# Gated cross-attention and a routed LoRA MLP on one core: decay exps with a bias, M one body earlier, a shorter LoRA chain

### Which function is being tuned?

```python
# attention, per head (q is the normalized x, k = v = ctx)
log_D = where(ltr, fg_mat[1:, 1:], -inf) + ig^T          # 128 x 128
D = exp(log_D - log_D.max(-1))
C = (q @ k^T) / sqrt(dh) * D
h = C / (max(|C.sum(-1)|, exp(-max)) + EPS) @ v;  hn = (h - mean) * rsqrt(var + EPS) * ln_scale
x = x + tanh(g_xattn) * hn
# MLP, for each of the two experts a token is sent to
u1 = n(x) @ A1^T;  w_topk, idx = top_k(softmax(n(x) @ W_r^T + b_r), 2)
for k in (0, 1):
    oh = one_hot(idx[:, k])
    hdn = gelu(n(x) @ W1^T + b1 + (u1 * oh) @ B1 * 2)
    z2 = (hdn @ A2^T) * oh
    res += w_topk[:, k] * (hdn @ W2^T + b2 + z2 @ B2 * 2)
x = x + tanh(g_ffn) * res
```

### What does the change do?

Five things are changed:

- GpSimd's subtraction `acol - M` is dropped. ScalarE takes `exp(-M + acol)` with the column of `acol` as the bias, head by head: 8 instructions of 128x128 in place of one of 128x1024. The broadcast of M lands in two halves with a semaphore each. The exps of the first half, and that of `em`, move from step 2 to step 0; the mask of the first half follows them on GpSimd.
- M, `FM` and `acol` are made at step 7 of the body that makes the gates (for `p`), not at step 0 of the next one.
- The second LoRA chain on VectorE has six operations in place of eight, in another order of arithmetic.
- The router's tail (four small operations behind GpSimd's power) moves from step 0 to step 2.
- The residual copy `xres` comes by a transfer of its own, not by a GpSimd copy of `xin`. One of the router's mask products covers both experts.

```diff
@@ ScalarE
             def decays(m, j0):
+                half = m_bc[j0 // 2]
+                act.wait_ge(half.sem, half.at(m, 16))
+                if j0 == 0:
+                    act.wait_ge(mx_d.sem, mx_d.at(m, 4))
                 for j in (j0, j0 + 1):
-                    act.wait_ge(arg_g.sem, arg_g.at(m, j + 1))
-                    act.activation(unit(j), unit(j), ACT.Exp).then_inc(dec_a.sem, 1)
+                    for h in range(8):
+                        d = unit(j)[:, h, :]
+                        last = act.activation(d, d, ACT.Exp, bias=acol[:, 8 * j + h:8 * j + h + 1], scale=-1.0)
+                    last.then_inc(dec_a.sem, 1)
...
                     if i == 0:
                         if ok(u_):
                             gelu(u_, NS - 1, True)
                             hi(u_, NS - 1)
+                        if ok(m):
...
+                            act.activation(em[:, :], FM[:, :], ACT.Exp, scale=-1.0).then_inc(em_a.sem, 1)
+                            decays(m, 0)
                         if ok(t):
                             act.wait_ge(z_p.sem, z_p.at(t, 1))
...
-                    if i == 2 and ok(m):
-                        decays(m, 0)
                     if i >= 1 and ok(t):
                         hi(t, i - 1)
                     if i == 2 and ok(m):
-                        act.activation(em[:, :], FM[:, :], ACT.Exp, scale=-1.0).then_inc(em_a.sem, 1)
                         decays(m, 2)
@@ GpSimd
-                    pool.tensor_copy(xres[:, :, :], xin[:, :, :]).then_inc(cp_x.sem, 1)
...
-                    for j in range(4):
-                        d = unit(j)
-                        pool.tensor_tensor(d, a_of(j), d, ALU.subtract).then_inc(arg_g.sem, 1)
+                    causal(m, 0)
...
+                    causal(m, 2)
@@ VectorE, step 1: the second LoRA chain
-                        ts(uv[:, 2:4], uu[:, :, 1, :], 1.0 / WS, None, ALU.mult)
-                        stt(uv[:, 0:2], uu[:, :, 0, :], 1.0 / WS, uv[:, 2:4], ALU.mult, ALU.add)
-                        tt(uv[:, 0], uv[:, 0], uv[:, 1], ALU.subtract)
-                        tt(uv[:, 2], uv[:, 1], bce[1], ALU.mult)
-                        tt(uv[:, 3], uv[:, 0], bce[0], ALU.mult)
-                        tt(uv[:, 1], uv[:, 2], uv[:, 3], ALU.add)
-                        dve.tensor_copy(z2sp[:, :, 0, :], uv[:, 1])
-                        tt(z2sp[:, :, 1, :], uv[:, 1], z2sp[:, :, 0, :], ALU.subtract)
+                        dve.tensor_copy(uv[:, 2:4], uu[:, :, 0, :])
+                        tt(uv[:, 2:4], uu[:, :, 1, :], uv[:, 2:4], ALU.add)
+                        stt(uv[:, 0:2], uv[:, 2:4], 1.0 / WS, masks, ALU.mult, ALU.mult)
+                        tt(uv[:, 2], uv[:, 0], uv[:, 1], ALU.add)
+                        dve.tensor_copy(z2sp[:, :, 0, :], uv[:, 2])
+                        tt(z2sp[:, :, 1, :], uv[:, 2], z2sp[:, :, 0, :], ALU.subtract)
@@ VectorE: the router's tail, and M
                     if i == 2 and ok(t):
+                        router(t, True)
                         dve.tensor_copy(rtk[:, :], rt[:, :]).then_inc(xo_d.sem, 1)
...
+                    if i == 7 and ok(p):
+                        dve.wait_ge(lf_p.sem, lf_p.at(p, 1))
+                        ... aT, MT, FM, acol of p, as before at step 0 for m
...
                     if i == 0:
                         if ok(u_):
                             combine(u_, NS - 1)
-                        if ok(m):
-                            ... aT, MT, FM, acol of m
                         if ok(t):
                             router(t, False)
-                            router(t, True)
@@ TensorE: the four gate products that M is made from move from step 0 (for m) to step 7 (for p)
@@ SP: M to DRAM and back for p at the end of the body, in two halves; xres loaded for m
+                    sp.dma_start(xres[:, :, :], x_d[m]).then_inc(ld_r.sem, 16)
```

More of the change, by code:

```diff
@@ L135, in flamingo_kernel @@
         rtk = sb("rtk", [P, 2 + 4 * NE])
-        ohd = sb("ohd", [P, 2, NE])
+        ohs = sb("ohs", [P, 2, NE])
         c2 = sb("c2", [P, 2])
@@ L159, in flamingo_kernel @@
         ld_c = cnt("ld_c", 0)
-        ld_x, ld_k, ld_v = cnt("ld_x", 16), cnt("ld_k", 16), cnt("ld_v", 16)
+        ld_x, ld_k, ld_v, ld_r = cnt("ld_x", 16), cnt("ld_k", 16), cnt("ld_v", 16), cnt("ld_r", 16)
         ld_w = [cnt(f"ld_w{i}", 0) for i in range(SB)]
         w_hi, w_lo = cnt("w_hi", 0), cnt("w_lo", 0)
-        m_wr, m_bc, st_o = cnt("m_wr", 16), cnt("m_bc", 16), cnt("st_o", 16)
+        m_wr, st_o = cnt("m_wr", 16), cnt("st_o", 16)
+        m_bc = [cnt(f"m_bc{b}", 16) for b in range(2)]
         passed = cnt("passed", 0)
         c_pool, c_dve, c_act = cnt("c_pool", 0), cnt("c_dve", 0), cnt("c_act", 0)
-        cp_x, cp_k, cp_v = cnt("cp_x", 1), cnt("cp_k", 2), cnt("cp_v", 2)
+        cp_k, cp_v = cnt("cp_k", 2), cnt("cp_v", 2)
         ln1, rs1, q_nd = cnt("ln1", 3), cnt("rs1", 2), cnt("q_nd", 2)
@@ L176, in flamingo_kernel @@
         em_a, em_p, em_s = cnt("em_a", 1), cnt("em_p", 1), cnt("em_s", 1)
-        arg_g, dec_a, dec_g = cnt("arg_g", 4), cnt("dec_a", 4), cnt("dec_g", 4)
+        dec_a, dec_g = cnt("dec_a", 4), cnt("dec_g", 4)
         qk_p, c_d, c_hi, c_lo = cnt("qk_p", 8), cnt("c_d", 8), cnt("c_hi", 8), cnt("c_lo", 8)
@@ L188, in flamingo_kernel @@
         xt_p, xt_h, xt_l = cnt("xt_p", 2), cnt("xt_h", 2), cnt("xt_l", 2)
-        ro_p, ro_d, ro_e, z_p, z_s = cnt("ro_p", 1), cnt("ro_d", 24), cnt("ro_e", 1), cnt("z_p", 2), cnt("z_s", 2)
+        ro_p, ro_d, ro_e, z_p, z_s = cnt("ro_p", 1), cnt("ro_d", 23), cnt("ro_e", 1), cnt("z_p", 2), cnt("z_s", 2)
         base_p, g0_a, del_p, g1_a = cnt("base_p", NS), cnt("g0_a", 2 * NS), cnt("del_p", NS), cnt("g1_a", 2 * NS)
@@ L195, in flamingo_kernel @@
         w2_p = cnt("w2_p", NS)
-        z2_d, z2_p, z2_s, y_p, y_d = cnt("z2_d", 8), cnt("z2_p", 1), cnt("z2_s", 1), cnt("y_p", 1), cnt("y_d", 2)
+        z2_d, z2_p, z2_s, y_p, y_d = cnt("z2_d", 6), cnt("z2_p", 1), cnt("z2_s", 1), cnt("y_p", 1), cnt("y_d", 2)
         xo_d = cnt("xo_d", 3)
@@ L233, in unit @@
             return decay[:, j // 2, 8 * (j % 2):8 * (j % 2) + 8, :]
-        def a_of(j):
-            return acol[:, 8 * j:8 * j + 8].unsqueeze(2).to_broadcast([P, 8, P])
         def steps(eng, body):
@@ L255, in load @@
             def load(n):
-                if past(n - 1):
-                    sp.wait_ge(cp_x.sem, cp_x.at(n - 1, 1))
                 if past(n - 1):
@@ L276, in weights, with spread_m @@
                     sp.dma_start(dst, src).then_inc(ld_w[j % SB].sem, 16)
+            def spread_m(n):
+                sp.wait_ge(mx_d.sem, mx_d.at(n, 3))
+                if past(n - 1):
+                    sp.wait_ge(m_bc[1].sem, m_bc[1].at(n - 1, 16))
+                sp.dma_start(mscr, MT[:, :]).then_inc(m_wr.sem, 16)
+                sp.wait_ge(m_wr.sem, m_wr.at(n, 16))
+                for b in range(2):
+                    if past(n - 1):
+                        sp.wait_ge(c_d.sem, c_d.at(n - 1, 4 * b + 4))
+                    sp.dma_start(decay[:, b, :, :].rearrange("p h s -> p (h s)"),
+                                 mscr[b * NH:(b + 1) * NH, :].rearrange("h s -> (h s)").partition_broadcast(P))\
+                        .then_inc(m_bc[b].sem, 16)
             def body(t):
@@ L292, in body @@
                         weights(j)
+                    spread_m(p)
                     return
                 if ok(m):
-                    sp.wait_ge(mx_d.sem, mx_d.at(m, 3))
                     if past(m - 1):
[L298 to L304, removed]
+                        sp.wait_ge(po_d[1].sem, po_d[1].at(m - 1, 9))
+                    sp.dma_start(xres[:, :, :], x_d[m]).then_inc(ld_r.sem, 16)
                 if ok(p):
@@ L312, in body @@
                     sp.dma_start(o_d[u_], xoo[:, 2:4, :]).then_inc(st_o.sem, 16)
+                if ok(p):
+                    spread_m(p)
             steps(sp, body)
@@ L318, in _, with causal @@
         def _(pool):
+            def causal(m, j0):
+                for j in (j0, j0 + 1):
+                    pool.wait_ge(dec_a.sem, dec_a.at(m, j + 1))
+                    apart(pool, m, passed)
+                    d = unit(j)
+                    pool.affine_select(out=d, in_=d, compare_op=ALU.is_ge, fill=0.0, base=0,
+                                       pattern=[[0, 8], [1, P]], channel_multiplier=-1).then_inc(dec_g.sem, 1)
             def body(t):
@@ L338, in body @@
                     if past(m - 1):
[L339 to L342, removed]
-                    pool.tensor_copy(xres[:, :, :], xin[:, :, :]).then_inc(cp_x.sem, 1)
-                    if past(m - 1):
                         pool.wait_ge(av_p.sem, av_p.at(m - 1, 4))
@@ L484, in body @@
                             hi(u_, NS - 1)
+                        if ok(m):
+                            if past(m - 1):
+                                act.wait_ge(em_p.sem, em_p.at(m - 1, 1))
```

(81 more changed lines are left out.)

### What does the profiler show before the change?

The page is one execution under the profiler, slowest core; times in us unless marked ns, Lnnn a source line. Parts: engine busy times, 40 slices in busy tenths (PEclk is TensorE's granted clock), DMA queues, the critical chain, the costliest instruction groups (busy, mean ns, idle before and its releaser), DMA issues.

```text
span 1349.9 us, 32640 instructions
## 1 busy us (share of the span) xinstructions
PE 1141.5 (85%) x12496; PEld 827.1 (61%) x12496; DVE 1127.6 (84%) x2034; ACT 716.1 (53%) x1354; POOL 520.1 (39%) x343
## 2 busy tenths in 40 slices
PE   2248989799898979989898898979989898998997
PEld 1146657566566756656576665756756575675764
DVE  5688989888898988889888897988889898988844
ACT  4446655365564546556464655636456454755442
POOL 3544352433335342343434325343433524333200
PEclk9999999999998999999899998999989999999998
DMA  7711030202103030120302003030200302010000
GB/s 234 254 68 43 2 126 2 109 16 78 47 0 125 0 109 16 46 79 0 125 0 109 16 8 117 0 113 12 99 25 0 125 0 109 16 64 17 2 17 16
DMA packets 31508, 79.01 MB, mean 59 GB/s; under 512 B 5232, under 2 KB 14064, under 8 KB 28784
## 3 DMA queue, kind: packets, MB, share of 16 engines
q1 hardware_dynamic: 31472, 78.52, 16.0%
HBM read 69.86 MB, written 8.65 MB: 58 GB/s over the span
## 4 chain that ended last, share of the span: by engine, by line
PE 36%; DVE 35%; issue 14%; ACT 10%; POOL 2%; DMA 1%; DVEq 1%; SPq 0%; ACTq 0%; POOLq 0%
PE y L847 15%; PE hid L847 13%; DVE hid L575 4%; DVE hid L573 4%; ACT gv_h L442 3%; PE u_lora L847 3%; PE ring L847 3%; DVE gv_l L580 2%; DVE uv L714 2%; DVE uv L716 2%; ACT hid L420 2%; DVE x L633 2%; DVE uc L761 2%; DVE Ct L592 2%; DVE uc L630 1%
## 5 line engine op out<-in xcount | busy, mean ns | idle before, releaser
L847 PE MATMUL hid<-xT_h,w_h 128*128 128x256 f16 x1024 | 280.3, 274 | 6.0 <-ACT hid L420 4.2
L847 PE MATMUL hid<-xT_l,w_h 128*128 128x256 f16 x1024 | 279.9, 273 | 0.0
L847 PE MATMUL hid<-xT_h,w_l 128*128 128x256 f16 x1024 | 279.8, 273 | 0.0
L420 ACT ACTIVATE hid<-hid,b1s 128x256 f32<-128x256 f32 x512 | 207.1, 474 | 89.3 <-PE hid L847 59.4
L847 PE MATMUL y<-w_h,gv_h 128*128 128x512 f16 x512 | 197.9, 386 | 0.0
L847 PE MATMUL y<-w_l,gv_h 128*128 128x512 f16 x512 | 197.7, 386 | 0.0
L847 PE MATMUL y<-w_h,gv_l 128*128 128x512 f16 x512 | 197.4, 386 | 0.0
L847 PE MATMUL u_lora<-a,gv_h 128*128 128x128 f16 x1024 | 165.1, 223 | 24.9 <-DVE gv_l L580 11.5
L847 PE MATMUL u_lora<-a,gv_l 128*128 128x64 f16 x1024 | 163.5, 195 | 0.0
L440 ACT ACTIVATE gv_h<-hid 128x512 f16<-128x512 f32 x128 | 80.6, 630 | 155.5 <-DVE hid L573 155.5
L400 POOL TENSOR_TENSOR st<-st,mhalf 128x16 f32<-128x16 f32 x32 | 102.5, 3202 | 123.2 <-DVE st L621 123.2
(11 more groups left out here) (191 smaller groups left out, 2875.4 us busy)
## 6 DMA issues: line engine op xcount, KB each, us to landing
decay<-mscr SPq DMA_DIRECT2D x16, 2048.0 KB, 7.3
xin<-in_x SPq DMA_DIRECT2D x16, 512.0 KB, 8.0
kin<-in_ctx_T SPq DMA_DIRECT2D x16, 512.0 KB, 9.0
vin<-in_ctx_tok SPq DMA_DIRECT2D x16, 512.0 KB, 4.8
out<-xoo SPq DMA_DIRECT2D x16, 512.0 KB, 2.8
hid<-in_w1t SPq DMA_DIRECT2D x2, 1024.0 KB, 5.9
xoo<-in_w2t SPq DMA_DIRECT2D x2, 1024.0 KB, 9.3
xoo<-in_w1t SPq DMA_DIRECT2D x1, 1024.0 KB, 9.1
```

What stands on the lines that cost most here:

```text
L420: act.activation(hid[:, int(second), i % 2, k * T:(k + 1) * T], H[i % 2][:, k * T:(k + 1) * T], ACT.Gelu_apprx_tanh, bias=b1s[:, 2 * i + k ...
L847: return pe.matmul(out_, l, r, start=start, stop=stop, skip_group_check=True)
```

### What were the times without the change?

| | |
|---|---|
| time, median of 3 | 1352.85 us (1350.23 to 1354.53) |
| profiled execution: time, span | 1351.76 us, 1349.9 us |
| TensorE matmul busy | 1141.5 us (85%) |
| VectorE busy | 1127.6 us (84%) |
| ScalarE busy | 716.1 us (53%) |
| GpSimd busy | 520.1 us (39%) |
| chain that ended last | PE 36%, DVE 35%, issue 14%, ACT 10%, POOL 2% |

### What was expected?

TensorE was taken to hardly wait outside step 2. Per body, 4.8 us gained less 0.8, 0.5, 2.4 and 0.3 left 0.8, or 12 us over 15 bodies: 1341 us, 1314 to 1366 in 8 of 10 cases.

### Did it help?

New time over old: 1.0251, so slower.

The changed kernel took 1386.1 us (median; 1384.76 to 1386.98) where the kernel before took 1352.5 beside it: a ratio of 1.0251, 95% interval 1.0238 to 1.0263, so 2.5% or 33.6 us slower. The forecast was 1341 us with a range to 1366, so faster, and the kernel became slower.

A forecast was written before the change was run, and what follows sets the result against it.

The forecast's parts named there:

- The router's tail: Step 2, on VectorE's path: the tail moved there was to cost about 0.8 us a body.
- The second load of ScalarE's table: End of step 2 on ScalarE: a load back after the sixteen exps, 1.28 us of the 5.9 us forecast there.
- TensorE's wait of 4.8 us a body: Step 2: TensorE's wait for VectorE's second LoRA chain was to go, the chain falling from 8.4 to about 2.4 us.
- the price of a small exp: End of step 2 on ScalarE: sixteen exps at 0.21 us each, 3.4 us in all.
- The stretch on ScalarE: End of step 2, last fp16 copy to next gelu: 3.5 us was to become 5.9, a debt of 2.4.
- The forecast's own strongest counter-case: ScalarE: exps at 0.3 us or M's first half late at step 0; 1.5 to 2 us a body, near 1370 us.
- The extra change of ScalarE's table at step 0: Step 0 on ScalarE: changing the table back, 1.28 us, was to delay the first gelu by perhaps 0.5 us.
- M ahead of the combination of step 7: Step 7: M's 1.2 us before the combination, partly paid by the dropped residual copy, was to cost 0.3 us.
- four debts of 4.0: Per body: router's tail 0.8, step 0 table change 0.5, end of step 2 2.4, M at step 7 0.3 us.

### Why was the prediction wrong?

**The main cause** of the 33.6 us is the bias column on the sixteen exps that ScalarE runs at the end of step 2, between the last fp16 copy and the gelu for which TensorE waits. Without the bias on those exps alone, still sixteen of them, the kernel took 1339.9 us, 46 less than the changed kernel's 1386.1 and 1% less than the kernel before. An exp of 128x128 took 385 ns with the column and 293 without it in one run, 4.77 and 3.30 us for sixteen. The count of instructions is the smaller part: as two wide exps without bias the kernel took 1330.0. Without the bias those decays come out near 1, but their values are not the reason: with the first half's exps run without bias, whose decays are then near 1 too, the kernel still took 1381.8 us at the same mean clock (0.947, and 0.946 in the changed kernel). The second load of ScalarE's table in that stretch, 1.28 us, was in the forecast; no run took it away by itself.

The Trainium skill, page "ScalarE: Activation LUTs", section "What ACT_TABLE_LOAD costs", says that each operand given as a pointer to one value per partition adds about 93 ns to an activation. The trace agrees: 385 less 293 is 92.

**Right: what the change removes.** The forecast was that without GpSimd's 7.6 us of subtractions the second LoRA chain would fall from 8.4 to about 2.4 us and TensorE's wait of 4.8 us a body would go. The chain took 2.25 us, and of 15 such waits one of 2.3 us is left in the trace. With the subtractions back on GpSimd two of the chain's operations took 2.05 and 1.87 us again, in a chain of the same six operations, so what made these long is the neighbour and not the count of operations. The Trainium skill, page "SBUF — State Buffer", section "Who interferes with whom", says that a VectorE instruction with two inputs in SBUF contends with a GpSimd instruction that reads SBUF. The trace agrees: a product of 128x128 with both inputs in SBUF took 1.98 us beside the subtractions, and another operation of that size, also with both inputs there, 0.29 behind them.

**Wrong, the step that failed: the price of a small exp.** The sum put sixteen exps at 0.21 us each, 3.4 us, from the gap between the exp of `em` and the next one. That exp has no bias. Sixteen without bias do take 3.30 us; with the column they took 4.77. The stretch on ScalarE was forecast 2.4 us longer, and grew by 4.0, from 3.40 to 7.41 us. The forecast's own strongest counter-case, an exp of 0.3 us, is what came; it was priced at 1.5 to 2 us a body and an end near 1370 us, 16 us short of what was measured.

**Left out: TensorE's clock behind its waits.** The sum counted waits as if the work behind them ran at its usual pace. In the changed kernel TensorE waits 5.1 us for the gelu; behind that wait the granted clock was 0.50 (1.2 GHz), and step 4 took 1.05 us more. At the turn of the body, behind a wait of 1.95 us, it was 0.50 again, and 1.28 us were lost. In both places the kernel before ran at 1.00. It had one such stretch of its own, behind the wait for `z2sp` (0.55 and 0.60 from 584 to 588 us), which went with that wait; the sum had no term for that either. The body's mean granted clock fell from 0.98 to 0.94. Without the bias on the second half's exps it was 0.98, and that is how 1.47 us off the exps shortened a body by 3.42: the clock stayed at 1.00 at the turn of the body, and the half-clock stretch of step 4 was shorter.

**Smaller terms.** The router's tail was put at 0.8 us and took 0.74 from its first operation to the copy behind it. The extra change of ScalarE's table at step 0 was put at 0.5; it delayed the first gelu by 1.28, one load, and the LoRA chain by 0.99. M ahead of the combination of step 7 was put at 0.3 and cost 0.33 there. With M behind the combination the kernel took 1382.6 us (1379.7 to 1387.4), within its spread the same, because M then lands too late for the exps of step 0. Ahead of the first body 5.2 us were added, which the forecast did not have; the trace shows ScalarE there waiting 8.6 us for the first half of M and running 4.8 us of exps twice between its copies of the weights. No run tried that part by itself.

**The net.** The forecast gain of 0.8 us a body was a term of 4.8 less four debts of 4.0. In the body read in both traces the gain was 6.1 (the chain got that much shorter), and the debts were 1.0 for the table at step 0, 0.9 between the chain and the next combination with the router's tail in it, 4.0 at the end of step 2, 0.3 for M, and 2.3 at half clock: 2.4 us lost, and 2.0 in the mean of the bodies, 29.4 us in all. With the exps near the price that the sum had for them, so without the bias, the kernel took 1339.9 us, next to the forecast of 1341. That fit is luck in part: the gain that was put too low, the clock that was left out and the 5 us ahead of the first body happened to cancel.

### What carries over to other kernels?

Folding a subtraction into an activation's bias removes a pass on another engine but is paid by every instruction that carries the column. When a wide activation has to be cut into sixteen so that each gets its own bias, price them from a row of that very form: here 0.298 us apiece with the bias (4.77 / 16), 0.206 without (3.30 / 16), and 1.0 us for eight heads in one wide instruction. Look where the longer stretch lies before counting it: 2.8 us less at step 0, where ScalarE was idle, were worth 4 us in all, and the same 2.8 us ahead of the gelu that TensorE waits for were worth 56. Exps of both halves in that idle stretch were not tried.

### What did the runs show of the hardware that was not expected?

The loss from a wait of TensorE does not scale with the wait. 1.47 us less on ScalarE shortened a body by 3.42 us, because a stretch at half clock vanished at the turn of the body and another in step 4 got shorter. At the turn of the body TensorE waited 1.95 us in the changed kernel and the clock then fell to 0.50; with the bias left out it waited 1.94 us at the same place and the clock stayed at 1.00 (from 640 to 648 us in that run). With the second half's exps wide both came in one run: waits of 1.91 and 1.94 us at that place in two of its bodies were followed by 1.00 and by 0.50. What decides between the two is not settled by these runs.

GpSimd's hold on VectorE is as dear for a tiny operation as for a large one: with the subtractions back on GpSimd, a 128x16 product of 0.18 us took 1.82 us beside a subtraction of 128x1024, and an addition of 128x128 of 0.29 us took 1.87.
